# A time mix whose work is dealt out anew among the engines, with 18 TensorE products of a tile of ones during the first loads

## The diff under test

- The g projection of a batch moves on TensorE from unit 7 of the step before into unit 1 of its own step; ScalarE's `g_out` moves with it. The mixed inputs get a third buffer for it (`SLOT`).
- VectorE's second "now" multiply moves from ahead of the first scan of a step to behind the last read of the step before. In the first step the "now" parts move to units 1 and 2.
- The input norm is applied by ScalarE (scale 1/std, bias -mean/std), and VectorE computes only the bias.
- The variance of the heads is laid out as 128 partitions x 64 tokens in place of 32 x 256, by 16 products in place of 4; four ScalarE copies (`place_rstd`) put 1/std into the blocks of a tile that is zero elsewhere, and `head_out` is repeated four times so that one product still spreads it.
- The output product is split by token half over units 6 and 7.
- On ScalarE the first decay tile of the next batch comes ahead of `result_out`.
- At the start TensorE runs 18 products of a tile of ones into `ps_y`, not used by anything, before it waits for the first loads; the order of the first batch's work changes too.

```diff
@@
 QR = P // TQ
+LQ = L // TQ
+WARM = 18
 UNITS = 8
@@
         self.rstd = sb("rstd", [P, TT])
+        self.offset = sb("offset", [P, TT])
         self.normed = sb("normed", [P, TT, C])
...
         self.rstd_done = sem("ln_rstd_done", 1)
+        self.offset_done = sem("ln_offset_done", 1)
         self.normed_done = sem("ln_normed_done", 1)
@@
 
+    def vector_offset(self, dve, n):
+        dve.wait_ge(self.rstd_done.sem, self.rstd_done.all(n))
+        dve.scalar_tensor_tensor(self.offset[:, :], self.moments[:, :, 0], -1.0, self.rstd[:, :], ALU.mult, ALU.mult)\
+           .then_inc(self.offset_done.sem, 1)
+
+    def scalar_normalise(self, act, n, par):
+        act.wait_ge(self.offset_done.sem, self.offset_done.all(n))
+        act.wait_ge(self.turned_done.sem, self.turned_done.all(n - 1))
+        for t in range(TT):
+            r = act.activation(self.normed[:, t, :], self.x[par][:, t, :], ACT.Identity,
+                               bias=self.offset[:, t:t + 1], scale=self.rstd[:, t:t + 1])
+        r.then_inc(self.normed_done.sem, 1)
+
     def vector_normalise(self, dve, n, par):
@@
         head_sum = sb("head_sum", [P, CT, C // S])
-        head_out = sb("head_out", [C // S, CT, P])
+        head_out = sb("head_out", [P, CT, P])
         prev = sb("prev", [P, B, CT])
...
         unused = sb("unused", [P, 1])
+        warm = sb("warm", [P, L])
         vec = {name: vecs[:, i, :] for i, name in enumerate(TIME_VECS)}
@@
         shift = sb("shift", [P, CT, L])
-        mixed = [sb(f"mixed{i}", [P, CT, L]) for i in range(2)]
+        mixed = [sb(f"mixed{i}", [P, CT, L]) for i in range(3)]
         mix_act = sb("mix_act", [P, 3, L])
@@
         y_sb = sb("y_sb", [P, CT, L])
-        head_rstd = sb("head_rstd", [C // S, L])
+        head_rstd = sb("head_rstd", [P, LQ])
+        rstd_quarters = sb("rstd_quarters", [P, TQ, LQ])
         yg = sb("yg", [P, CT, L])
@@
         consts_done = sem("consts_done", 0)
+        warm_set = sem("warm_set", 0)
         w_mix_scaled = sem("w_mix_scaled", 0)
@@
         rstd_done = sem("rstd_done", 1)
+        rstd_placed = sem("rstd_placed", 1)
         rstd_ps = sem("rstd_ps", 2)
@@
             if part == 0:
+                eng.wait_ge(now_done.sem, now_done.all(n - 2))
                 eng.wait_ge(y_normed.sem, y_normed.all(n - 3))
@@
         V, K, W, R, G = range(1, 6)
+        SLOT = [0, 1, 0, 1, 2]
         ln.normed_done.ahead = 2
@@
             dve.memset(half[:, :], -0.5).then_inc(consts_done.sem, 1)
+            dve.memset(warm[:, :], 1.0).then_inc(warm_set.sem, 1)
             dve.memset(eps[:, :], EPS).then_inc(consts_done.sem, 1)
...
             dve.memset(wide[:, :, 0:1], 0.0).then_inc(consts_done.sem, 1)
+            dve.memset(rstd_quarters[:, :, :], 0.0).then_inc(consts_done.sem, 1)
             dve.memset(mix_act[:, :, :], 1.0).then_inc(consts_done.sem, 1)
-            grant(dve, [ln.stats_done, ln.normed_done, mix_scaled, mix_added, kv_done, scanned, s0_used, read_out, now_done,
+            grant(dve, [ln.stats_done, mix_scaled, mix_added, kv_done, scanned, s0_used, read_out, now_done,
                         g_done, yg_done, y_normed])
@@
                     dve.wait_ge(shift_done.sem, shift_done.all(n))
+                    dve.wait_ge(proj_ps.sem, proj_ps.at(n - 1, R))
+                elif j == 4:
                     dve.wait_ge(proj_ps.sem, proj_ps.all(n - 1))
-                if j >= 2:
+                elif j >= 2:
                     dve.wait_ge(proj_ps.sem, proj_ps.at(n, j - 1))
-                dve.tensor_tensor(mixed[j % 2][:, :, :], ps_mix[:, :, :], shift[:, :, :], ALU.mult)\
+                dve.tensor_tensor(mixed[SLOT[j]][:, :, :], ps_mix[:, :, :], shift[:, :, :], ALU.mult)\
                    .then_inc(mix_scaled.sem, 1)
...
                 dve.wait_ge(mix_scaled.sem, mix_scaled.at(n, j + 1))
-                dve.tensor_tensor(mixed[j % 2][:, :, :], mixed[j % 2][:, :, :], xa[:, :, 1:L + 1], ALU.add)\
+                dve.tensor_tensor(mixed[SLOT[j]][:, :, :], mixed[SLOT[j]][:, :, :], xa[:, :, 1:L + 1], ALU.add)\
                    .then_inc(mix_added.sem, 1)
@@
 
+            def norm_input(n):
+                ln.vector_rstd(dve, n)
+                ln.vector_offset(dve, n)
+
             def start():
...
                 scale_weights()
-                ln.vector_rstd(dve, 0)
-                ln.vector_normalise(dve, 0, 0)
+                norm_input(0)
                 shifts(0)
...
                 centre_s0(0, 0)
-                ln.vector_moments(dve, 1, 1, with_eps=False)
                 mix(0, 0)
                 add(0, 0)
-                ln.vector_rstd(dve, 1)
-                ln.vector_normalise(dve, 1, 1)
-                for j in range(1, 5):
+                mix(0, 1)
+                add(0, 1)
+                ln.vector_moments(dve, 1, 1, with_eps=False)
+                for j in range(2, 5):
                     mix(0, j)
                     add(0, j)
+                norm_input(1)
 
...
                 for u in range(UNITS):
-                    if u == 0 and prev_batch:
-                        now_part(n, par, 1)
                     unit_scan(n, u)
-                    if u == 0 and not prev_batch:
-                        rkf_part(n, par)
-                        for i in range(2):
-                            now_part(n, par, i)
+                    if not prev_batch:
+                        if u == 1:
+                            rkf_part(n, par)
                     if next_batch:
@@
                         if u == 4:
-                            ln.vector_rstd(dve, n + 2)
-                        if u == 5:
-                            ln.vector_normalise(dve, n + 2, par)
+                            norm_input(n + 2)
+                    if not prev_batch and u in (1, 2):
+                        now_part(n, par, u - 1)
                     if u == 6:
@@
                     unit_read(n, par, u)
+                    if u == 7 and next_batch:
+                        now_part(n + 1, 1 - par, 1)
 
@@
         def _(pool):
-            pool.wait_ge(consts_done.sem, 7)
+            pool.wait_ge(consts_done.sem, 8)
 
@@
         def _(act):
-            grant(act, [proj_out, std_done, y_copied, wide_done, x_added])
-            act.wait_ge(consts_done.sem, 7)
+            grant(act, [proj_out, std_done, y_copied, wide_done, x_added, ln.normed_done])
+            act.wait_ge(consts_done.sem, 8)
             act.activation(unused[:, :], eps[:, :], ACT.Sqrt)
@@
                 act.wait_ge(var_ps.sem, var_ps.all(n))
-                act.activation(head_rstd[:, :], ps_turn[0:C // S, 0, :], ACT.Sqrt, bias=eps[0:C // S, 0:1])\
+                act.activation(head_rstd[:, :], ps_turn[:, 0, 0:LQ], ACT.Sqrt, bias=eps[:, 0:1])\
                    .then_inc(std_done.sem, 1)
...
                    .then_inc(x_added.sem, 1)
+
+            def place_rstd(n):
+                act.wait_ge(rstd_done.sem, rstd_done.all(n))
+                for q in range(TQ):
+                    rows = slice(q * QR, (q + 1) * QR)
+                    r = act.activation(rstd_quarters[rows, q, :], head_rstd[rows, :], ACT.Copy)
+                r.then_inc(rstd_placed.sem, 1)
 
@@
                 ln.scalar_std(act, 0, eps[:, 0:1])
+                ln.scalar_normalise(act, 0, 0)
                 for part in range(2):
                     turned_out(0, part)
-                ln.scalar_std(act, 1, eps[:, 0:1])
                 mix_tanh(0)
...
                 widen(0, 0)
+                ln.scalar_std(act, 1, eps[:, 0:1])
+                ln.scalar_normalise(act, 1, 1)
                 r_out(0, 0)
-                turned_out(1, 0)
-                g_out(0, 0)
-                turned_out(1, 1)
+                for part in range(2):
+                    turned_out(1, part)
 
@@
                     ln.scalar_std(act, n + 2, eps[:, 0:1])
+                g_out(n, par)
+                if prev_batch:
+                    place_rstd(n - 1)
                 if next_batch:
@@
                     decay_tanh(n + 1)
-                    widen(n, 3)
+                if second_next:
+                    ln.scalar_normalise(act, n + 2, par)
+                widen(n, 3)
+                if next_batch:
                     decay(n + 1)
                     r_out(n + 1, 1 - par)
-                else:
-                    widen(n, 3)
                 if second_next:
...
                         turned_out(n + 2, part)
+                if next_batch:
+                    widen(n + 1, 0)
                 if prev_batch:
                     result_out(n - 1)
-                if next_batch:
-                    widen(n + 1, 0)
-                    g_out(n + 1, 1 - par)
                 y_out(n)
@@
                 norm_std(n)
+                place_rstd(n)
                 norm_scale(n)
@@
             grant(pe, [ln.turned_done, proj_ps, now_ps, now_read, unit_summed, mix_ps])
-            pe.wait_ge(first_in.sem, 16 * 5)
-
-            def hidden(n):
```

(81 more changed lines are left out.)

## The program it belongs to

```python
# time mix; B, L, C = 8, 256, 512; 32 heads of S = 16
xa = _ln(x, ln1_w, ln1_b)
sx = concatenate([state[:, 1][:, None], xa[:, :-1]], axis=1) - xa
t = tanh((xa + sx * maa_x) @ maa_w1).reshape(B, L, 5, -1)
m = einsum('blfd,fdc->blfc', t, maa_w2)            # mw, mk, mv, mr, mg
xw = xa + sx * (maa_w + mw)                         # and xk, xv, xr, xg
w = exp(-exp(time_decay + tanh(xw @ decay_w1) @ decay_w2))
r, k, v = xr @ Wr.T, xk @ Wk.T, xv @ Wv.T
g = silu(xg @ Wg.T)
def step(s, inp):                                   # over the 256 tokens
    k_l, v_l, w_l, r_l = inp
    a = k_l[..., :, None] * v_l[..., None, :]
    out = einsum('bhs,bhst->bht', r_l, faaaa * a + s)
    return a + w_l[..., None] * s, out
gm, gv = mean(y, axis=-1), mean((y - gm) ** 2, axis=-1)     # per head
y = ((y - gm) * rsqrt(gv + EPS)) * gn_w + gn_b
x = x + y * g @ Wo.T
```

## Baseline

| what | us |
|---|---|
| median of 3 runs (2247.26 to 2257.92) | 2249.83 |
| the profiled execution | 2253.2 |
| its span | 2251.0 |
| TensorE busy in the span | 1946.9 (86%) |
| VectorE busy in the span | 1604.4 (71%) |
| ScalarE, GpSimd busy | 943.0, 475.0 |
| start of the first and the last of GpSimd's 64 unit products | 64.5, 784.2 |

### One profiled run, no edit

The page is one execution under the profiler, slowest core; times in us unless marked ns, Lnnn a source line. Parts: engine busy times, 40 slices in busy tenths (PEclk is TensorE's granted clock), DMA queues, the critical chain, the costliest instruction groups (busy, mean ns, idle before and its releaser), DMA issues. The chain is left out here.

```text
span 2251.0 us, 35506 instructions
## 1 busy us (share of the span) xinstructions
PE 1946.9 (86%) x12576; PEld 1538.1 (68%) x12576; DVE 1604.4 (71%) x2728; ACT 943.0 (42%) x2285; POOL 475.0 (21%) x238
## 2 busy tenths in 40 slices
PE   6788988989899358977999998689989957999998
PEld 4566655665656127866788786577778846999987
DVE  4687888888887937746777776567777747666764
ACT  1212212222121115426767776477667734223231
POOL 0333424334344500000010000101011002222331
PEclk9888988989899678998999999799999978999999
DMA  4444444454444422222010001401111023000000
GB/s 162 103 101 110 117 113 116 101 124 114 110 116 102 110 77 94 93 77 95 15 54 28 29 19 38 157 24 44 45 63 58 20 81 123 20 28 28 19 19 19
DMA packets 67242, 167.00 MB, mean 74 GB/s; under 512 B 9392, under 2 KB 25008, under 8 KB 58256
## 3 DMA queue, kind: packets, MB, share of 16 engines
q1 hardware_dynamic: 62736, 156.74, 25.0%
q10 hardware_dynamic: 4352, 8.39, 1.0%
HBM read 139.94 MB, written 25.17 MB: 73 GB/s over the span
## 5 line engine op out<-in xcount | busy, mean ns | idle before, releaser
L643 POOL TENSOR_TENSOR tm_unit<-tm_unit,tm_kT 128x2040 f32<-128x2040 f32 x64 | 266.2, 4160 | 501.0 <-DVE tm_unit L545 379.7
L538 DVE TENSOR_TENSOR_SCAN tm_unit<-tm_wide,tm_unit 128x512 f32<-128x512 f32 x256 | 291.7, 1201 | 0.6
L1672 ACT ACTIVATE ca_prob<-ca_low,ca_low_min 128x256 f32<-128x256 f32 x256 | 127.0, 498 | 91.4 <-DVE ca_low_min L1478 88.8
L1672 ACT ACTIVATE sa_prob<-sa_low,sa_low_min 128x256 f32<-128x256 f32 x256 | 127.0, 498 | 82.3 <-DVE sa_low_min L1478 77.4
L227 PE MATMUL ff_ps_hid<-ff_lnT_hi,ff_w_hi 128*128 128x256 f32 x512 | 145.9, 285 | 7.2 <-issue 4.4
L545 DVE TENSOR_TENSOR tm_unit<-tm_unit,tm_rT 128x2048 f32<-128x2048 f32 x64 | 151.6, 2368 | 0.3 <-issue 0.2
L1470 DVE TENSOR_TENSOR sa_low<-sa_ps_score,sa_mask_neg 128x512 f32<-128x512 f32 x128 | 82.4, 685 | 93.7 <-PE sa_ps_score L1800 93.5
L880 PE MATMUL tm_ps<-tm_unit,tm_pick 128*32 128x256 f32 x1024 | 82.8, 447 | 72.6 <-DVE tm_unit L545 72.6
L228 PE MATMUL ff_ps_hid<-ff_lnT_lo,ff_w_hi 128*128 128x256 f32 x512 | 145.4, 284 | 0.0
L229 PE MATMUL ff_ps_hid<-ff_lnT_hi,ff_w_lo 128*128 128x256 f32 x512 | 145.4, 284 | 0.0
L1470 DVE TENSOR_TENSOR ca_low<-ca_ps_score,ca_mask_neg 128x512 f32<-128x512 f32 x128 | 82.3, 685 | 83.3 <-PE ca_ps_score L1800 83.3
(11 more groups left out here) (309 smaller groups left out, 5479.7 us busy)
## 6 DMA issues: line engine op xcount, KB each, us to landing
tm_unit<-v_rows SPq DMA_DIRECT2D x64, 1024.0 KB
ff_stage<-in_w SPq DMA_DIRECT2D x16, 512.0 KB, 4.7
tm_x<-in_x SPq DMA_DIRECT2D x8, 512.0 KB, 12.7
v_rows<-tm_vT SPq DMA_DIRECT2D x32, 128.0 KB, 3.3
tm_res<-in_x SPq DMA_DIRECT2D x8, 512.0 KB, 3.8
x_stage<-tm_res ACTq DMA_DIRECT2D x8, 512.0 KB, 3.6
cm_x<-x_stage SPq DMA_DIRECT2D x8, 512.0 KB
cm_res<-x_stage SPq DMA_DIRECT2D x8, 512.0 KB
```

What stands on the lines that cost most here:

```text
L538: r = dve.tensor_tensor_scan(buf[:, i, :], decays, buf[:, i, :], 0.0, ALU.mult, ALU.add)
L643: pool.tensor_tensor(buf[:, :, 1:L], buf[:, :, 1:L], kT[par][:, c, 1:L].unsqueeze(1).broadcast_to([P, UW, L - 1]), ALU.mult)\
L1672: r = act.activation(prob[h % LIVE][:, t, :], low[h % LIVE][:, t, :], ACT.Exp, bias=low_min[h % LIVE][:, t:t + 1], scale=-1.0, accum_out=r ...
```

## Measured

The edit saved 2.8% of the run time.

The changed kernel takes 2188.28 us in the median (2182.65 to 2190.80, 4 runs) against 2249.61 us for the kernel before in the same comparison: a ratio of 0.9718, with a 95% interval of 0.9686 to 0.9749, or 61 us less. The profiled execution has a span of 2185.5 us.

What follows compares the result with a forecast made beforehand. The prediction took VectorE to set the pace, held up by TensorE: about 8 us less a step, 56 us over seven steps, plus 2 us from the warm-up products, total 58 us, so 2192 us (range 2172 to 2218 us).

Steps and rivals of the forecast that it cites:

- The place of g: Moving the g projection from between the two "now" products into unit 1 removes 5 to 6 us of "now" waits a step.
- The split of the output product: Half of the output product moves from unit 6 to 7, off the same TensorE queue; no size of its own.
- VectorE's lighter work: VectorE loses the normalising pair (1.0 us) and about 1.3 us of its reciprocal: 2 us less a step.
- The mixing waits and the clock: Of 9.7 us idle before mixing multiplies, 2 us less a step, as the clock should not fall after the idle slice.
- What g costs in its new place: The g projection in unit 1 makes TensorE late for the mix of unit 2: 1 to 2 us more a step.
- The head: At the start, warm-up products overlap the loads and may spare 2 us; the first batch's later g shortens it somewhat.
- The last step and the finish: The last step is bound by VectorE alone; the finish swaps a shorter reciprocal for four small copies: no gain.

## Looking back

### Why the prediction was right

**The main cause.** The kernel gained 61 us (2249.6 to 2188.3 us, ratio 0.9718), of which the profiled execution shows 55.9 us in the time mix: 45.4 us in the seven steps between VectorE's first reads of the first and of the last batch (646.2 us before, 600.9 after), and 11.9 us ahead of them. In the seven steps it is that VectorE no longer waits for the products of the "now" term: those waits fell from 51.0 to 5.7 us there. The g projection, 7.1 us of matmul, stood in TensorE's fixed order between the two now products. With g alone put back there in the changed kernel, the now waits were 51.6 us again and the time 2237.0 us. The ratio to the kernel before is 0.993 with it there and 0.9718 with it in the gap, so about 48 us of the 61 hang on where g stands, once the other moves are made. This is not what g's old place cost in the kernel before, since with g back the split output product stands between the now products too. By the seven steps: 22.6 us less with g moved alone, 5.3 us more with all but g moved, and 45.4 us less with both. Neither half gives the gain by itself.

**The place of g (forecast: 5 to 6 us a step).** Right in kind, and somewhat small: over the seven steps the now waits lost 45.3 us, 6.5 a step. But they are two waits with two causes. Only the wait for the second now product stood behind g: 34.8 us before, 5.0 a step, and 0.0 with g moved alone. The first one, 16.2 us or 2.3 a step, was still 14.7 us with g moved alone; it hung on the output product (next paragraph). The kernel with g moved alone took 2226.7 us, 26 us less than the kernel before on the same chip: in the seven steps the now waits fell by 36.3 us and the mixing waits rose by 12.6 us. The gain of the whole change is one of g together with the rest.

**The split of the output product (forecast: off the same queue, without a number).** With the output product again in one piece ahead of the first now product, the kernel took 2201.3 us, 13 us more than the changed one, and the now waits were 17.0 us, all at the first now product, against 16.2 us at that one before. So some 2 us a step of what the forecast gave to g belong to the split, which deserved a term of its own.

**VectorE's lighter work (forecast: 2 us a step, 14 us in all).** This step of the sum failed. The work did go: the reciprocal takes 0.5 in place of 1.7 us, and the normalising pair of 1.0 us runs on ScalarE in 1.5 us. But with the old norms put back on VectorE, and the old layout of the variance too, the kernel took 2183.8 us and reached the channel mix at 775.5 us, against 2188.3 and 776.4 us with them changed. VectorE was idle for 53.3 us of the seven steps in that run and for 65.9 in the changed kernel, 6.6 of the latter in one wait at the turn of the loop that the other run does not have. Here VectorE waits for TensorE in nearly every unit, and the freed time turned into a longer wait.

**The mixing waits and the clock (forecast: 2 us a step less).** This step failed too: the waits of VectorE's five mixing multiplies of a step, 55.4 us over the seven steps, became 52.6, 0.4 a step less. The total hides two opposite movements. At the second to fourth mixing multiply of a step, behind the place where the clock no longer falls, the waits fell from 35.2 to 11.6 us. At the last one they grew from 15.1 to 28.5 us, and at the first from 5.1 to 12.7 us, of which 6.6 are the turn of the loop.

One of the two half-clock stretches did go. After TensorE had been idle for half of a 12 us slice, the kernel before ran the next one at a granted clock of 0.52, near the 1.2 GHz level; with g in that gap the slice has 1.00, all at 2.4 GHz. The other stretch did not go, because its cause was not g, and it came earlier: ScalarE's tanh of the decay stood behind four scaling operations that waited for VectorE, TensorE idled 2.6 to 3.2 us for it in six steps, about as before, but the eight decay products behind it, at full clock in five of the seven steps before (1.99 us), now took 2.7 to 3.8 us in six. In one such step TensorE idled 3.15 us, and then took 3.78 in place of 1.99 us for each of the two groups of eight 64x256 products that follow. The last mixing multiply waited 4.1 to 5.2 us in six of the seven steps. With that tanh moved ahead of the scaling this wait was 0.0 us in every step, and the kernel took 2178.2 us; why so little came of it is that the multiply of k and r then waited 15.5 us more for ScalarE's copy of r. The Trainium skill, TensorE: Matmul & The Clock Gate, section "What's actually happening", has the clock throttled by default and released by activity; the granted clock in this trace agrees in direction.

**What g costs in its new place (forecast: 1 to 2 us a step).** In the changed kernel the mixing multiply right behind g waits 0.2 to 2.0 us, against 0.8 to 2.4 us before, so it costs nothing there. With g moved alone that multiply waited 3.2 to 5.0 us in five of the seven steps. One thing that makes room was overlooked: the variance now takes 32 instructions on four groups of 32 output partitions and 0.65 us, where 8 instructions on one group took 1.91 us. With the old layout and the old norms back, this wait was 1.3 to 1.6 us in five of the seven steps, and 0.3 to 0.4 us in four of the changed kernel's.

**The head (forecast: 2 us for the 18 products of ones, and "somewhat" for the rest).** VectorE reaches its first read at 75.7 us in place of 87.6, 11.9 us earlier. The products of ones bring little of it: without them GpSimd's first unit product starts at 62.7 us in place of 61.3, and the first read at 76.1 in place of 75.7. The forecast meant them to spare the slow start of the hidden products, and of this they spared two of nine. Their effect on the whole was not settled. With g moved alone the first read was at 86.9 us, so g is not the reason either. In the kernel before, the rkf product and both now multiplies of the first batch, these with waits of 4.4 and 2.2 us, stood ahead of that read; the change puts them behind it. From the end of the first scans to the first read it is 13.0 us before and 4.1 us after. That this reordering makes most of the 11.9 us is read from the traces and wasn't tried alone.

**The last step and the finish (forecast: nothing).** Nearly right: the last step became 2.6 us longer and the finish 1.3 us shorter.

**The sum.** The forecast was 58 us, 56 in seven steps of 8 us and 2 at the head; the time mix gave 55.9 in the profile, 45.4 in seven steps of 6.5 us and 11.9 at the head. That the total fits is luck: the steps came out 11 us lower and the head 10 us higher. Within the steps some 28 us of VectorE work and mixing waits were counted that brought at most 3, against 7 to 14 us for g's new place that it did not cost. What stays open is how the gain divides: 26 us for g alone, 13 for the split and about 12 at the head make 51 of 61, and the parts interact, so no exact share can be given.

### What to carry to other kernels

Where every engine has one fixed order, look for a small product that the pacing engine waits for and that stands behind a large one whose result nobody needs soon; move the large one into a gap of the same engine, and ask what stands behind it there. Ask it of both directions: here g moved alone and all but g moved gave little or nothing in the steps, and only the two together gave 45 us. Do not pay yourself for work taken off the pacing engine while its waits for another engine are several us a step. When a wait goes, look for the one behind it on the same engine. And compare whole phases by a mark in the trace, since an untouched phase may differ by more than the effect sought.

### What the runs showed of the hardware that was not expected

**A VectorE operation stretched over a whole GpSimd operation.** With the waits shorter, the row loads set the start of more of GpSimd's unit products (25 of its waits, 197.3 us, end on these DMAs, and 12, 121.3 us, before; the one at the start is 60.9 and 64.0 us of it), and such a product may then start beside an addition of VectorE. In the changed kernel:

```profile
441.73 1.22 DVE L505 TENSOR_TENSOR tm_mixed<-tm_ps,tm_shift 128x1024 f32<-128x1024 f32 x1 [0.32 <-PE tm_ps L875]
...
442.90 3.81 POOL L673 TENSOR_TENSOR tm_unit<-tm_unit,tm_kT 128x2040 f32<-128x2040 f32 x1 [12.18 <-DMA tm_unit<-v_rows]
...
442.99 4.80 DVE L510 TENSOR_TENSOR tm_mixed<-tm_mixed,tm_xa 128x1024 f32<-128x1024 f32 x1
```

The addition, with both inputs in SBUF, takes 4.80 us where its fellows take 1.23: about GpSimd's 3.81 us and its own time. From 150 to 690 us there are four operations stretched by over 2 us in the changed kernel and none in the kernel before, though that one has it at its start, where an addition takes 5.42 us beside the first unit product. The Trainium skill, SBUF — State Buffer, section "SBUF: two separate sides", says that VectorE and GpSimd lock a shared port pair for a whole instruction, VectorE also where it has two SBUF inputs; this trace agrees for the additions. The "now" multiply, with one input in PSUM, keeps its 0.69 us wholly inside such a product, five times from 241 to 589 us. The scans do not fit: both their inputs are in SBUF, and beside a GpSimd product four of them take their usual time all the same:

```profile
77.92 4.55 DVE L565 TENSOR_TENSOR_SCAN tm_unit<-tm_wide,tm_unit 128x512 f32<-128x512 f32 x4
78.15 3.81 POOL L673 TENSOR_TENSOR tm_unit<-tm_unit,tm_kT 128x2040 f32<-128x2040 f32 x1 [2.29 <-DVE tm_unit L572]
```

The stretched operations are one place where a shorter wait is given back, 12.3 us in the seven steps of the changed kernel.

**Four groups of 32 output partitions at once.** The variance has the same sums before and after, as 8 instructions of 256 columns on one group (1.91 us) or 32 of 64 columns on four (0.65 us). The Trainium skill, TensorEngine Tiling (Array Packing), section "Key Properties", says that tiles work independently of one another; the trace agrees, with a factor of 2.9.

**The turn of the loop.** In the step that begins with the jump back (at 332 us of the changed kernel) TensorE idled 3.75 us for nothing that the profile shows, ran the hidden product at half clock behind it, and VectorE waited 6.63 us at its first mixing multiply, against 0.0 us in the steps around it. The kernel before had no such gap at that turn, and neither had the run with the old norms put back; the other five had one of 2.1 to 5.7 us. Why was not tried.
